# Inverse roots of the norms taken by GpSimd's power operation in layers 1 to 3

### Which function is being tuned?

```python
def _gn(v, G=32, eps=1e-05):
    g = v.reshape(B_, H_, W_, G, C_ // G)
    m = jnp.mean(g, axis=(1, 2, 4), keepdims=True)
    s = jnp.var(g, axis=(1, 2, 4), keepdims=True)
    return ((g - m) / jnp.sqrt(s + eps)).reshape(v.shape)

def _layernorm(x, g, b):            # inside layer 1, twice
    mu = jnp.mean(x, axis=-1, keepdims=True)
    var = jnp.mean(jnp.square(x - mu), axis=-1, keepdims=True)
    return (x - mu) * jax.lax.rsqrt(var + NORM_EPS) * g + b

x = x + _L0_conv_ref(_gn(x), ...)   # attention with relative positions
x = x + _L1_conv_ref(_gn(x), ...)   # layer norm, attention, layer norm, feed-forward
x = x + _L2_conv_ref(_gn(x), ...)   # attention in a 7 x 7 neighbourhood, 16 registers
x = x + _L3_conv_ref(_gn(x), ...)   # attention with relative positions
```

### What was edited?

In layers 1 to 3 GpSimd raises the group norm's 96x2 tile to the power -0.5, and in both layer norms of layer 1 the 96x256 tile. ScalarE's Ln and Exp and the Newton step are gone there. Layer 0 keeps them. VectorE adds the epsilon of the layer norm as soon as the variance matmul is done, and not after ScalarE's Ln. GpSimd issues the transfers of the mask rows at the start of its part of layer 1, and those of the register keys (12 of them) after the first layer norm of layer 1. TensorE runs 11 matmuls on zeros after the variance matmul, not 16.

```diff
+        POWER = sb("POWER", [CC, T])          # filled with -0.5 by GpSimd at the start
...
+            def inverse_root(out, of, done):
+                g.tensor_tensor(out, of, POWER[:, 0:of.shape[-1]], ALU.pow).then_inc(sem(done), 1)
+
             for l in range(LAYERS):
-                if l == 2:
+                if l == 1:
                     pool.wait_ge(*upto("scores", 0, NH))
                     ... (four transfers of mask rows)
+                if l:
+                    pool.wait_ge(*upto("ve", l, 1))
+                    inverse_root(GT[:, 5, :], GT[:, 0, :], "gn scale")
+                if l == 1:
+                    pool.wait_ge(*upto("ln ve", 1, 1))
+                    inverse_root(YN[:, :], VE[:, :], "ln scale")
...
                 if l == 1:
                     ... (twelve transfers of register keys)
+                    pool.wait_ge(*upto("ln ve", 3, 1))
+                    inverse_root(YN[:, :], VE[:, :], "ln scale")
...
             def layer_norm(t):                # ScalarE
-                act.wait_ge(*upto("ln var psum", t, 1))
-                A(Y0[:, :], PB[0:CC, 0:T], ACT.Ln, bias=EPS[0:CC, :]).then_inc(sem("ln ln"), 1)
-                act.wait_ge(*upto("ln ln", t, 1))
-                A(Y0[:, :], Y0[:, :], ACT.Exp, scale=-0.5).then_inc(sem("ln y0"), 1)
...
             for l in range(LAYERS):           # ScalarE
-                rsqrt_gn(l)
                 if l == 0:
+                    rsqrt_gn(l)
...
+                if l:                         # VectorE, group norm
+                    dve.wait_ge(*upto("gn scale", l, 1))
+                else:
                     ... (wait for Exp, three operations of the Newton step)
...
-                dve.wait_ge(*upto("ln ln", t, 1))        # VectorE, layer norm
+                dve.wait_ge(*upto("ln var psum", t, 1))
                 V.tensor_scalar(VE[:, :], PB[0:CC, 0:T], LN_EPS, None, ALU.add).then_inc(sem("ln ve"), 1)
-                ... (waits, three operations of the Newton step)
+                dve.wait_ge(*upto("ln scale", t, 1))
...
                 ins.then_inc(sem("ln var psum"), 1)      # TensorE, layer norm
-                keep_warm(free, 16)
+                keep_warm(free, 11)
```

More of the change, by code:

```diff
@@ L82, in build @@
         EPS = sb("EPS", [P, 1])
+        POWER = sb("POWER", [CC, T])
         VE = sb("VE", [CC, T])
-        Y0 = sb("Y0", [CC, T])
         YN = sb("YN", [CC, T])
@@ L233, in build @@
         signals = {name: {l: count for l in range(LAYERS)} for name, count in {
-            "channel stats": NC, "channel means": NC, "stats": 2, "gstats": 1, "ve": 1, "gm": 1, "y0": 1, "xn": 2,
+            "channel stats": NC, "channel means": NC, "stats": 2, "gstats": 1, "ve": 1, "gm": 1, "xn": 2,
             "v psum": 1, "k stack": 3 * 16, "max psum": NH, "max": NH, "v": 2, "early psum": 1, "early": 1, "mt psum": NG, "mt": NG,
@@ L241, in build @@
                     "q stack": {l: 3 * 16 for l in range(LAYERS)}, "later heads": {l: 6 * 16 for l in (1, 2)}}
+        signals |= {"y0": {0: 1}, "gn scale": {1: 1, 2: 1, 3: 1}}
         signals |= {"x": {l: 3 * NC if l == 1 else NC for l in range(LAYERS)}}
@@ L246, in build @@
         signals |= {name: {t: count for t in (1, 3)} for name, count in {
-            "ln mean": 1, "dev": 2, "sq": 2, "ln var psum": 1, "ln ve": 1, "ln ln": 1, "ln y0": 1, "ln t": 2, "ni": 2}.items()}
+            "ln mean": 1, "dev": 2, "sq": 2, "ln var psum": 1, "ln ve": 1, "ln scale": 1, "ln t": 2, "ni": 2}.items()}
         signals |= {name: {2: NG} for name in ("reg psum", "reg probs")}
@@ L355, in _ @@
                     (SELR[:, :, :], 0.0), (VX[:, :, :, :], 1.0), (NM[0][:, :, :].bitcast(F32), 0.0),
-                    (NM[1][:, :, :].bitcast(F32), 0.0), (ONESC[:, :], 1.0 / C), (EPS[:, :], LN_EPS), (VR[:, :, :], 0.0))):
+                    (NM[1][:, :, :].bitcast(F32), 0.0), (ONESC[:, :], 1.0 / C), (EPS[:, :], LN_EPS), (VR[:, :, :], 0.0), (POWER[:, :], -0.5))):
                 g.memset(tile, value).then_inc(sem("backgrounds"), 1)
@@ L593, in group_norm @@
                 V.tensor_copy(GM[:, :, :], group).then_inc(sem("gm"), 1)
[L595 to L600, removed]
+                if l:
+                    dve.wait_ge(*upto("gn scale", l, 1))
+                else:
+                    dve.wait_ge(*upto("y0", l, 1))
+                    link(V.tensor_tensor(GT[:, 3, :], GT[:, 2, :], GT[:, 2, :], ALU.mult))
+                    link(V.scalar_tensor_tensor(out=GT[:, 4, :], in0=GT[:, 3, :], scalar=-0.5, in1=GT[:, 0, :],
+                                                op0=ALU.mult, op1=ALU.mult))
+                    link(V.scalar_tensor_tensor(out=GT[:, 5, :], in0=GT[:, 4, :], scalar=1.5, in1=GT[:, 2, :],
+                                                op0=ALU.add, op1=ALU.mult))
                 dve.wait_ge(*upto("gm", l, 1))
@@ L610, in layer_norm @@
                         .then_inc(sem("dev"), 1)
-                dve.wait_ge(*upto("ln ln", t, 1))
+                dve.wait_ge(*upto("ln var psum", t, 1))
                 V.tensor_scalar(VE[:, :], PB[0:CC, 0:T], LN_EPS, None, ALU.add).then_inc(sem("ln ve"), 1)
[L613 to L619, removed]
+                dve.wait_ge(*upto("ln scale", t, 1))
                 for i in range(NC):
```

### What did one profiled run look like?

How to read it: one execution, slowest core, us unless ns; L and a number is a source line. 1 busy time by engine, 2 the same in 40 slices (tenths; PEclk the granted TensorE clock), 3 DMA queues, 4 the chain that set the end, 5 groups by cost and what they waited for, 6 DMA issues and landing times.

```text
span 224.5 us, 3106 instructions
## 1 busy us (share of the span) xinstructions
PE 206.9 (92%) x1188; PEld 133.5 (59%) x1188; DVE 98.3 (44%) x250; ACT 69.1 (31%) x149; POOL 29.0 (13%) x56
## 2 busy tenths in 40 slices
PE   7996689999979988999989979999999899889993
PEld 3694257675534766775448646666765586476751
DVE  3546143443454695534340354432234435463333
ACT  2432013164113123363155112133531042123540
POOL 7820672483000000000000000000000000000000
PEclk9998875599999999999999999769999999967999
DMA  5999879432300150000000005100000048000001
GB/s 143 274 233 183 183 205 327 111 15 65 77 0 3 35 159 18 3 0 0 0 3 0 0 1 165 45 3 0 3 0 0 3 115 230 6 0 3 0 1 35
DMA packets 11534, 14.86 MB, mean 66 GB/s; under 512 B 3312, under 2 KB 8848, under 8 KB 11504
## 3 DMA queue, kind: packets, MB, share of 16 engines
q1 hardware_dynamic: 7824, 12.23, 22.5%
q0 software_dynamic: 3248, 2.04, 5.5%
q10 hardware_dynamic: 448, 0.39, 0.6%
HBM read 8.10 MB, written 0.20 MB: 37 GB/s over the span
## 4 chain that ended last, share of the span: by engine, by line
PE 76%; DVE 11%; ACT 4%; DMA 4%; issue 2%; SPq 1%; POOL 0%; DVEq 0%; ACTq 0%; POOLq 0%
PE PC L901 11%; PE RING L786 11%; PE RING L878 9%; PE RING L879 7%; PE RING L835 6%; PE PB L923 5%; DMA QS<-RL 4%; DVE NM L701 3%; PE PB L804 3%; PE PC L914 3%; PE RING L1073 2%; PE PA L1079 2%; PE RING L1001 2%; PE PA L981 2%; PE PC L819 2%
## 5 line engine op out<-in xcount | busy, mean ns | idle before, releaser
L786 PE MATMUL RING<-WARM 128*128 128x512 bf16 x192 | 49.3, 404 | 2.0 <-POOL WARM L322 1.3
L701 DVE TENSOR_REDUCE NM<-RING 128x2 fp32r<-128x512 f32 (+1 forms) x48 | 30.7, 658 | 38.6 <-PE RING L835 38.3
L480 ACT ACTIVATE PR<-RING 128x512 f32<-128x512 f32 x48 | 28.2, 594 | 29.3 <-PE RING L879 28.6
L878 PE MATMUL RING<-QS,KS 128*128 128x256 f32 x96 | 32.9, 361 | 1.5 <-ACT MT L468 0.8
L786 PEld LDWEIGHTS RING<-WARM 128*128 128x128 bf16 x192 | 19.4, 104 | 24.6 <-issue 5.8
L879 PE MATMUL RING<-MT,SELM 128*128 128x256 f32 (+1 forms) x96 | 29.2, 322 | 0.0
L835 PE MATMUL RING<-KS,QS 128*128 128x256 f32 (+1 forms) x96 | 24.3, 354 | 4.7 <-DMA QS<-RL 2.5
L878 PEld LDWEIGHTS RING<-QS,KS 128*128 128x128 f32 x96 | 20.0, 208 | 12.6 <-issue 9.2
L901 PE MATMUL PC<-PR,VX 128*32 128x256 f32 x192 | 26.8, 404 | 0.0
L835 PEld LDWEIGHTS RING<-KS,QS 128*128 128x128 f32 x96 | 17.5, 231 | 10.1 <-issue 4.2
L879 PEld LDWEIGHTS RING<-MT,SELM 128*128 128x128 f32 (+1 forms) x96 | 20.0, 208 | 2.7 <-issue 1.1
(11 more groups left out here) (158 smaller groups left out, 254.8 us busy)
## 6 DMA issues: line engine op xcount, KB each, us to landing
WQKV<-in_w SPq DMA_DIRECT2D x2, 576.0 KB, 7.5
WO<-in_wo SPq DMA_DIRECT2D x4, 288.0 KB, 8.9
QS<-QHL SPq DMA_DIRECT2D x6, 192.0 KB, 6.2
W<-in_ff SPq DMA_DIRECT2D x2, 576.0 KB, 7.5
WQKV<-in_w SPq DMA_DIRECT2D x2, 432.0 KB, 6.3
KS<-in_hot POOLq DMA_DIRECT2D x4, 192.0 KB, 9.7
KS<-KH SPq DMA_DIRECT2D x4, 192.0 KB, 6.1
QS<-RH SPq DMA_DIRECT2D x4, 192.0 KB, 5.5
```

The lines of the kernel that those rows point to most:

```text
L480: A(PR[:, h % NPR, :], slot("e", l, h)[:, :], ACT.Exp).then_inc(sem("probs"), 1)
L701: V.tensor_reduce(NM[g % 2][:, :, h % GH], slot("m", l, h)[:, 0:2 * n_keys].rearrange("p (q k) -> p q k", q=2), AX.X, ALU.max, negate=True ...
L786: M(bank, WARM[:, 0:P], WARM[:, :], start=True, stop=True)
L878: M(dst, KS[:, h, KEY0 + k * P:KEY0 + (k + 1) * P], QS[l % 2][:, h, :], start=True, stop=False)
```

### How long did it take before?

| | |
|---|---|
| median of two runs | 229.57 us |
| the profiled execution's own time | 226.32 us |
| its span | 224.5 us |
| granted TensorE clock, mean | 0.932 |
| PE busy | 206.9 us (92%) |
| DVE busy | 98.3 us (44%) |
| ACT busy | 69.1 us (31%) |
| POOL busy | 29.0 us (13%) |

### Did it help?

Run time went up by 37.8%.

The change made the kernel much slower. It took 311.02 us (median of 11 runs, 308.73 to 313.04) against 229.44 us for the kernel before (median of 10 runs, 224.49 to 232.01). By these medians it is 81.6 us more, where 3.7 us less were forecast. The ratio is 1.378, with a 95% interval of 1.371 to 1.385.

What follows compares the result with a forecast made beforehand. The prediction took the norms' own chains, five inverse roots on the path, to bound the time. Group norms 1.7 us and layer norms 2 us gave 3.7 off 229.6, about 225.9; forecast 226.0 us, range 222.8 to 231.5.

Steps and rivals of the forecast that it cites:

- the price of the wide power: Layer norms: one GpSimd power on 256 columns with two inputs, estimated at 0.9 us, plus 0.1 for hops.
- The chain from variance to product: Layer norms: 2.38 us before, 1.4 with the power, epsilon's 0.42 included; 1.0 less, twice, 2 us.
- The place of the work: All five inverse roots lie on the path that sets the end, so any shortening comes off the total.
- 11 matmuls on zeros would reach nearly as far as the chain: Layer norms: TensorE's filling, 2.5 us at 0.226 each, still reaches nearly as far as the shorter chain.
- The group norms: Ln, Exp and Newton step, 1.08 us, become one small GpSimd instruction, 0.5 with hops; 0.6 less, three times, 1.7 us.
- The way to the other side: Power at 4.5 us makes each layer norm 2.5 us longer, lower clock some 2 more; about 235; slower by over 2%: 0.14.
- moving the register keys' transfers behind the first layer norm: Mask rows and register keys are moved early enough to be off the path; no time was counted for them.

### Why was the prediction wrong?

The prediction was wrong in size and in sign: about 226 us forecast, with 222.8 to 231.5 as the range, and 311.02 us measured against 229.44 us for the kernel before.

**The step that failed is the price of the wide power.** The prediction took 0.9 us for one GpSimd instruction on 96x256 values, worked out from a multiplication by a constant in the trace of before. It took 41.24 us, twice. The chain from variance to product was to shrink from 2.38 to 1.4 us and grew to 41.78 us. This is the main cause of the measured outcome: 2 x 39.4 = 78.8 of the 83.6 us that the span grew by. Three runs pin it down. With a multiplication in its place, which leaves out the inverse root of the layer norms, the instruction took 0.72 us and the kernel 224.05 us. With half of the columns it took 20.79 us and the kernel 271.3 us. With the layer norms put back to Ln, Exp and the Newton step, and the power kept in the group norms, the kernel took 226.51 us against 227.07.

**Why 96x2 values say nothing bad.** The same operation on the group norms' 96x2 tile takes 0.70 us. The durations at 2, 128 and 256 columns lie on a line of 0.160 us a column, and one partition with 256 columns takes as long as 96. A group norm pays for two columns, a layer norm for 256.

**The rest of the estimate.** The place of the work was read rightly: all five inverse roots lie on the path, and nothing hides a longer one. The 0.9 us would have been near enough for a plain function; with the multiplication the chain was 1.26 us, and 1.4 was written. That 11 matmuls on zeros would reach nearly as far as the chain failed with the price: they ended after 2.54 us, and TensorE then sat idle for about 41 us. The group norms were mis-sized too: GpSimd's small instruction and its hops were put at 0.5 us from tile to tile and measured 0.81 to 0.84, so a group norm won 0.24 to 0.28 us and not 0.6, three of them 0.8 us and not 1.7.

**The way to the other side had the right mechanism and the wrong size.** The prediction named a power that is dear for GpSimd as its strongest rival, priced 4.5 us an instruction with 2 us for a TensorE at a lower clock, and gave a chance of 0.14 to slower by over 2%. The power is nine times that, and the work behind the two waits took 7.2 us longer. The price was an assumption between rows of other functions, and no row of before held a power at all; a range with 231.5 at its upper end claimed knowledge that the profile didn't give.

**What a cold TensorE costs.** In the changed kernel TensorE idles some 40 us in each wait. Attention behind the first wait then took 4.94 us more, and the feed-forward part behind the second 2.25 us more, at a granted clock of 0.85 and 0.78 where it had been 1.00, with 0.52 and 0.50 (1.2 GHz) at their starts. With 199 matmuls on zeros behind each variance matmul in place of 11, the clock was 1.00 at both starts, the feed-forward part came back to 12.44 us, attention went from 42.39 to 38.41 (37.45 before), and the kernel took 306.06 us. The projections that open attention lost 2.37 us in the changed kernel and nothing with the 199. So 2.37 + 2.25 = 4.6 of the 7.2 us are a cold TensorE behind the waits. At these starts the trace agrees with the Trainium skill, "TensorE: Matmul & The Clock Gate", section "What's actually happening", which has the array at 1.2 GHz when it is idle and at 2.4 GHz when it is kept busy.

**What stays open.** The other 2.57 us of attention lie in its middle, in a second spell of low clock (0.54 from 127.5 to 135 us). The wait is not needed for it: with the multiplication in place of the power, where TensorE never waits long, the middle of attention lost 3.84 us at a clock of 0.50, while TensorE was busy for 9.61 of 10 us. With 199 matmuls on zeros it lost 0.96 us. Here the measurement differs from the same section's account of an array that is kept busy, and the measurement decides. What sets the spell off is not shown.

**The transfers.** That moving the register keys' transfers behind the first layer norm would cost nothing held for the work beside them: with the clock at 1.00 the part of layer 1 that contains all twelve of them took 10.34 us for the work that took 10.34 us before. Whether they have a part in the low clock some 16 to 20 us into attention is open. It shows in all six traces that have the transfers there, and neither in the kernel before nor in the one with the power in the group norms alone, which have them earlier; but the kernel before has a mean clock of 0.93 in layers 2 and 3, so low clock also comes without them.

The Trainium skill, "GPSIMD Engine Reference", section 3.1 "Elementwise — side-by-side cycle accounting", gives 4497 ns for an addition of two tensors with 2048 columns. An estimate for 256 columns from it, in proportion and with nothing for a fixed cost, is 4.497 / 8 = 0.56 us. The multiplication measured 0.72 us, of the same order. The power measured 41.24 us in the same form, so such a price can't be carried over to it.

### What carries over to other kernels?

A price holds for a function on an engine, not for an instruction's shape: before a function that no row of the profile has is put on the critical path at full width, run it once by itself at two sizes. On GpSimd the power to -0.5 costs 0.160 us for each float32 column, with 96 partitions as with one, which suits a tile of two columns and ruins one of 256; a layer norm whose inverse roots repeat on all partitions pays for its columns and not for its values, so a layout with few columns would be the thing to look at (not tried here). Where a long wait stays, count the cold TensorE behind it, and let its filling reach to the end of the wait: with 184 matmuls, which ended 3.9 us early at the second wait, the feed-forward part behind it stayed at 14.9 us, and with 199 it took 12.44. And look at the clock inside the work too, before a longer stretch is put down to the wait ahead of it: over a third of what was lost behind the two waits lay elsewhere.

### What did the runs show of the hardware?

- GpSimd's power operation on float32: 0.69 to 0.72 us for 96x2, 20.79 us for 96x128, 41.24 us for 96x256 and 41.24 us for 1x256. Its multiplication: 0.72 us for 96x256. The wide durations repeated to about 0.01 us.
- The first power in a program took at most 0.03 us longer than the later ones of its size (0.72, 0.69 and 0.69 us; 41.24 and 41.24 us), so hardly any cost of a first use shows.
- The clock can fall after work has come back. With 3.3 us of idle time ahead of them, the first projections ran at full level and later ones at half, 1.07 and 1.91 us for four.
- The clock can be at half level in the middle of work. With the multiplication in place of the power it was 0.50 for 10 us of attention in which TensorE was busy for 9.61 us; the kernel before had 1.00 over the same work.
